# Transposes of the normed row tiles moved from TensorE to VectorE and the DMA rings

### What does this kernel compute?

```python
h = jnp.maximum(_layernorm(x), 0.0)
S = (A + A.T) * 0.5 + I;  dinv = S.sum(1) ** -0.5
x = x + A @ ((dinv[:, None] * S * dinv[None, :]) @ h)        # products one and two
h = jnp.maximum(_layernorm(x), 0.0)                          # the h of the change
q = h @ W_q.T + b_q;  k = h @ W_k.T + b_k;  v = h @ W_v.T + b_v
z = scale * (q @ k.T) * A
z = jnp.where(z == 0.0, -10000.0, z)
x = x + jnp.maximum(jax.nn.softmax(z, axis=1) @ v, 0.0)
```

### Which lines change?

For tiles 0 to 14 TensorE no longer transposes the normed tile. ScalarE's queue moves it in SBUF in four issues of 64 KB into H_blk, which holds groups of 32 rows side by side, and VectorE transposes 32 x 32 blocks of that back into normed (h_turn). Features then stand in another order (partition k of tile a is feature 4k + a), so M_w and the rest take that order too (features, by_feature, by_tile). The halves of h follow three tiles behind the ring instead of one; they and the turn have other places in the lists. Tile 15 stays with TensorE, one step later in the first query group. bv_row shares its place with H_blk and is loaded after phase2; cbias is finished after the first query group.

```diff
+    H_blk = at("H_blk", [P, 4, P], f32, REG_R + 10 * KB + 512)
...
+    def by_feature(tile):
+        return tile.rearrange("p (k a) -> p a k", a=DT)
+    def by_tile(tile):
+        return tile.rearrange("p (a k) -> p a k", a=DT)
+    def features(tile, a):
+        return by_feature(tile)[:, a]
... # SyncE
-            sp.dma_start(bv_row[:, :], b_v.partition_broadcast(P)).then_inc(bias_in, 16)
...
+            sp.wait_ge(h_T, NT - 1)
+            sp.dma_start(bv_row[:, :], b_v.partition_broadcast(P)).then_inc(bv_in, 16)
...
             sp.wait_ge(h_T, NT)
+            sp.wait_ge(hT_lo, NT - 1)
             sp.wait_ge(cbias_ready, 1)
             adj_load(0, 0)
... # TensorE
-                    last = three(Z[a][:, :], w_hi(0, e)[:, rows], w_lo(0, e)[:, rows], w_hi(1, e), w_lo(1, e),
+                    last = three(Z[a][:, :], features(w_hi(0, e), a), features(w_lo(0, e), a), w_hi(1, e), w_lo(1, e),
...
                 for q in range(NQ):
-                    if q == 2 and (not isinstance(m, int) or m >= 1):
-                        transpose_h(m - 1, 1 - j)
                     pe.wait_ge(lo_ready, NQ * m + RING2 + q + 1)
...
-                    last = nc.tensor.transpose(Z[a][:, e * P:(e + 1) * P], w_tile(2, e)[:, a * P:(a + 1) * P], ident[:, :])
+                    last = nc.tensor.transpose(Z[a][:, e * P:(e + 1) * P], features(w_tile(2, e), a), ident[:, :])
...
-                    if a == 2 and isinstance(g, int) and g == 0:
+                    if a == 3 and isinstance(g, int) and g == 0:
                         transpose_h(NT - 1, 1)
... # ScalarE
+            def h_move(m, j):
+                act.wait_ge(norm_ready, m + 1)
+                for b in range(4):
+                    act.dma_start(H_blk[32 * b:32 * b + 32, :, :], normed[:, j, b * P:(b + 1) * P]).then_inc(hblk_in, 16)
...
             def phase2(m, j):
-                for q in range(1, NQ):
-                    a_hi(m, q)
-                if not isinstance(m, int) or m >= 1:
-                    h_hi(m - 1, 1 - j)
+                a_hi(m, 1)
+                if not isinstance(m, int) or m >= 3:
+                    h_hi(m - 3, 1 - j)
+                a_hi(m, 2)
+                a_hi(m, 3)
                 if not isinstance(m, int) or m < NT - 1:
                     a_hi(m + 1, 0)
+                if not isinstance(m, int) or m >= 1:
+                    h_move(m - 1, 1 - j)
... # VectorE, norm1
                 if not isinstance(m, int) or m >= 2:
-                    dve.wait_ge(h_T, m - 1)
+                    dve.wait_ge(hT_lo, m - 1)
+                if not isinstance(m, int) or 1 <= m < NT - 1:
+                    dve.wait_ge(h_T, m)
...
+            def h_turn(m, j):
+                dve.wait_ge(hblk_in, 64 * m + 64)
+                dve.wait_ge(cdot_ready, m + 1)
+                nc.vector.transpose(normed[:, j, :].rearrange("p (a i g) -> p g a i", a=DT, g=4),
+                                    H_blk[:, :, :].rearrange("p g (k a) -> p g a k", a=DT)).then_inc(h_T, 1)
... # VectorE, phase2
                 a_blocks(m, 2, j)
                 a_lo(m, 1)
+                if not isinstance(m, int) or m >= 3:
+                    h_lo(m - 3, 1 - j)
                 if later:
                     stats1(m - 1, 1 - j)
                 a_blocks(m, 3, j)
                 a_lo(m, 2)
+                if not isinstance(m, int) or m >= 2:
+                    h_turn(m - 2, j)
                 if later:
                     norm1(m - 1, 1 - j)
                 if more:
                     a_blocks(m + 1, 0, 1 - j)
                 a_lo(m, 3)
-                if later:
-                    h_lo(m - 1, 1 - j)
                 if more:
                     a_blocks(m + 1, 1, 1 - j)
                     a_lo(m + 1, 0)
... # VectorE, behind phase2
             stats1(NT - 1, 1)
+            h_lo(NT - 3, 1)
             norm1(NT - 1, 1)
-            dve.wait_ge(cdot_ready, NT)
-            nc.vector.tensor_scalar(cbias[:, :], cbias[:, :], c0[:, 0:1], None, ALU.add).then_inc(cbias_ready, 1)
```

More of the change, by code:

```diff
@@ L198, in build @@
         h_T, hT_hi, hT_lo = sem("h_T"), sem("hT_hi"), sem("hT_lo")
+        hblk_in = sem("hblk_in")
+        bv_in = sem("bv_in")
         v_done = sem("v_done")
@@ L438, in m_product @@
             def m_product(a):
-                rows = slice(a * P, (a + 1) * P)
                 for e in range(DT):
-                    last = three(Z[a][:, :], w_hi(0, e)[:, rows], w_lo(0, e)[:, rows], w_hi(1, e), w_lo(1, e),
+                    last = three(Z[a][:, :], features(w_hi(0, e), a), features(w_lo(0, e), a), w_hi(1, e), w_lo(1, e),
                                  e == 0, e == DT - 1)
@@ L462, in transpose_h @@
                 pe.wait_ge(norm_ready, m + 1)
[L463 to L466, removed]
+                pe.wait_ge(wprod_lo, 2 * DT)
+                pe.wait_ge(h_T, m)
                 for a in range(DT):
-                    last = nc.tensor.transpose(Z[j][:, a * P:(a + 1) * P], normed[:, j, a * P:(a + 1) * P], ident[:, :])
+                    last = nc.tensor.transpose(Z[j][:, a * P:(a + 1) * P], features(normed[:, j, :], a), ident[:, :])
                 last.then_inc(h_T, 1)
@@ L706, in _ @@
             u_hi(NT - 1, 1)
+            def h_move(m, j):
+                act.wait_ge(norm_ready, m + 1)
+                for b in range(4):
+                    act.dma_start(H_blk[32 * b:32 * b + 32, :, :], normed[:, j, b * P:(b + 1) * P]).then_inc(hblk_in, 16)
             def h_hi(m, j):
                 act.wait_ge(h_T, m + 1)
-                nc.scalar.activation(HT[:, 0:DT, ds(m * P, P)], Z[j][:, :].rearrange("p (a n) -> p a n", a=DT),
+                turned = Z[j][:, :] if isinstance(m, int) and m == NT - 1 else normed[:, j, :]
+                nc.scalar.activation(HT[:, 0:DT, ds(m * P, P)], turned.rearrange("p (a n) -> p a n", a=DT),
                                      ACT.Relu).then_inc(hT_hi, 1)
             def phase2(m, j):
-                for q in range(1, NQ):
-                    a_hi(m, q)
-                if not isinstance(m, int) or m >= 1:
-                    h_hi(m - 1, 1 - j)
+                a_hi(m, 1)
[3 more added lines that the diff above has]
+                a_hi(m, 3)
                 if not isinstance(m, int) or m < NT - 1:
                     a_hi(m + 1, 0)
+                if not isinstance(m, int) or m >= 1:
+                    h_move(m - 1, 1 - j)
             for a in range(DT):
                 act.wait_ge(wprod_done, a + 1)
-                nc.scalar.activation(M_w[:, 0, a, :], Z[a][:, :], ACT.Copy, scale=SCALE).then_inc(wprod_hi, 1)
+                nc.scalar.activation(by_tile(M_w[:, 0, a, :]), by_feature(Z[a][:, :]), ACT.Copy, scale=SCALE).then_inc(wprod_hi, 1)
                 if a == DT - 2:
@@ L730, in _ @@
                 nc.scalar.activation(WvT[:, 0, a, :], Z[a][:, :], ACT.Copy).then_inc(wprod_hi, 1)
-            for m in range(2):
-                phase2(m, m)
-            with act.Fori(1, NT // 2 - 1) as i:
+            for m in range(4):
+                phase2(m, m % 2)
+            with act.Fori(2, NT // 2 - 1) as i:
                 for j in range(2):
@@ L742, in q_hi @@
                     if a == 2 and isinstance(g, int) and g == 0:
+                        h_hi(NT - 2, 0)
+                    if a == 3 and isinstance(g, int) and g == 0:
                         h_hi(NT - 1, 1)
@@ L746, in q_hi @@
                                          bias=qbias[:, a:a + 1]).then_inc(qt_hi, 1)
+            h_hi(NT - 3, 1)
             def exps(t, j):
@@ L936, in bias_row @@
                 if (n, t) == (0, 0):
-                    dve.wait_ge(bias_in, 48)
+                    dve.wait_ge(bias_in, 32)
                     dve.wait_ge(w_in, 16 * 6)
@@ L1006, in _ @@
             for a in range(DT):
-                blk = slice(a * P, (a + 1) * P)
-                nc.vector.scalar_tensor_tensor(junk[:, blk], TB[0][:, blk], SCALE, ident[:, :], ALU.mult, ALU.mult,
+                nc.vector.scalar_tensor_tensor(junk[:, a * P:(a + 1) * P], features(TB[0][:, :], a), SCALE, ident[:, :],
+                                               ALU.mult, ALU.mult,
                                                accum_out=qbias[:, a:a + 1]).then_inc(wsmall_ready, 1)
@@ L1045, in norm1 @@
                                                accum_out=cbias[:, ds(m, 1)]).then_inc(cdot_ready, 1)
+            def h_turn(m, j):
[3 more added lines that the diff above has]
+                                    H_blk[:, :, :].rearrange("p g (k a) -> p g a k", a=DT)).then_inc(h_T, 1)
             def h_lo(m, j):
                 dve.wait_ge(hT_hi, m + 1)
-                nc.vector.scalar_tensor_tensor(HT[:, DT:2 * DT, ds(m * P, P)], Z[j][:, :].rearrange("p (a n) -> p a n", a=DT),
+                turned = Z[j][:, :] if isinstance(m, int) and m == NT - 1 else normed[:, j, :]
+                nc.vector.scalar_tensor_tensor(HT[:, DT:2 * DT, ds(m * P, P)], turned.rearrange("p (a n) -> p a n", a=DT),
```

(21 more changed lines are left out.)

### Where does the old version spend its time?

One profiled execution on the slowest core, in us unless ns is written; L12 is line 12 of the kernel. 1 busy time (PEld: TensorE's weight loads), 2 busy tenths in 40 slices (PEclk: granted clock), 3 DMA queues, 4 the chain that ended last, 5 costly groups with the idle time before them and its releaser, 6 DMA issues.

```text
span 875.5 us, 11428 instructions
## 1 busy us (share of the span) xinstructions
PE 849.7 (97%) x3894; PEld 711.2 (81%) x3894; DVE 531.2 (61%) x1025; ACT 253.4 (29%) x507; POOL 52.2 (6%) x47
## 2 busy tenths in 40 slices
PE   4898999999999999999999999999999999999998
PEld 4786888888888888888899978887888788887886
DVE  2885533345577777777545386656663766656674
ACT  1544422234232222222212122312222222312242
POOL 0675000000000000000000000000000000000000
PEclk8999999999999999999999999999999999999999
DMA  9960004000377777765200365515555355515571
GB/s 343 387 231 0 1 1 155 1 0 0 50 144 134 134 140 144 140 136 107 89 9 0 68 125 121 119 50 121 121 120 121 68 120 122 117 54 120 121 121 48
DMA packets 166259, 91.95 MB, mean 105 GB/s; under 512 B 135889, under 2 KB 135889, under 8 KB 164177
## 3 DMA queue, kind: packets, MB, share of 16 engines
q1 hardware_dynamic: 166224, 91.51, 45.7%
HBM read 66.33 MB, written 8.39 MB: 85 GB/s over the span
## 4 chain that ended last, share of the span: by engine, by line
PE 81%; DVE 7%; DMA 4%; SPq 3%; issue 2%; ACT 1%; POOL 1%; DVEq 0%; ACTq 0%; POOLq 0%
PE bank L244 26%; PE bank L246 26%; PE bank L245 26%; SPq L255 3%; DVE P_T L831 2%; DMA S<-in_adj 2%; DVE prob L1115 1%; ACT prob L752 1%; DVE ring_lo L836 1%; DMA P_blk<-prob 1%; DMA prob<-in_adj 1%; PE bank L468 1%; POOL H L1251 1%; DVE junk L1120 1%; PE bank L376 1%
## 5 line engine op out<-in xcount | busy, mean ns | idle before, releaser
L244 PE MATMUL bank<-G_hi,ring_hi 128*128 128x512 f32 x256 | 101.9, 398 | 2.3 <-DVE G_lo L896 2.3
L244 PE MATMUL bank<-V,ring_hi 128*128 128x512 f32 x256 | 100.4, 392 | 3.8 <-DVE ring_lo L836 3.8
L244 PE MATMUL bank<-U,ring_hi 128*128 128x512 f32 x256 | 101.3, 396 | 0.2 <-DVE ring_lo L820 0.2
L246 PE MATMUL bank<-U,ring_lo 128*128 128x512 f32 x256 | 99.9, 390 | 0.0
L246 PE MATMUL bank<-G_hi,ring_lo 128*128 128x512 f32 x256 | 99.8, 390 | 0.0
L245 PE MATMUL bank<-U,ring_hi 128*128 128x512 f32 x256 | 99.7, 390 | 0.0
L246 PE MATMUL bank<-V,ring_lo 128*128 128x512 f32 x256 | 99.7, 389 | 0.0
L245 PE MATMUL bank<-G_lo,ring_hi 128*128 128x512 f32 x256 | 99.7, 389 | 0.0
L245 PE MATMUL bank<-V,ring_hi 128*128 128x512 f32 x256 | 99.6, 389 | 0.0
L246 PE MATMUL bank<-HT,q_T 128*128 128x512 f32 x256 | 99.6, 389 | 0.0
L245 PE MATMUL bank<-HT,q_T 128*128 128x512 f32 x256 | 99.6, 389 | 0.0
(11 more groups left out here) (126 smaller groups left out, 1420.7 us busy)
## 6 DMA issues: line engine op xcount, KB each, us to landing
S<-in_adj SPq DMA_DIRECT2D x16, 1024.0 KB, 14.6
A_blk<-in_adj SPq DMA_DIRECT2D x64, 256.0 KB, 4.6
prob<-in_adj SPq DMA_DIRECT2D x16, 1024.0 KB, 4.8
P_blk<-prob SPq DMA_DIRECT2D x60, 256.0 KB, 6.9
H<-in_x SPq DMA_DIRECT2D x4, 1024.0 KB, 14.8
x_in<-in_x SPq DMA_DIRECT2D x16, 256.0 KB, 2.6
x_scratch<-x_out SPq DMA_DIRECT2D x16, 256.0 KB, 2.1
x_in<-x_scratch SPq DMA_DIRECT2D x16, 256.0 KB, 2.7
```

Source lines behind the costliest of these rows:

```text
L244: nc.tensor.matmul(pe_out, hi_l, hi_r, start=first, stop=False)
L246: return nc.tensor.matmul(pe_out, lo_l, hi_r, start=False, stop=last)
```

### How fast was the old version?

| what | before |
|---|---|
| median of 3 runs | 878.35 us (876.83 to 878.75) |
| profiled execution: own time, span | 877.3 us, 875.5 us |
| PE, DVE, ACT busy over the span | 97%, 61%, 29% |
| 274 to 340 us (phase2): PE, DVE, ACT busy, DMA share | 66.0, 49.1, 17.6 us of 66.0; 0.73 |

### Did it help?

The edit cost 0.65% of the run time.

The changed kernel took 884.44 us (median of 6 runs, 883.41 to 886.18) against 878.77 for the kernel before in the same runs: ratio 1.0065, 95% interval 1.0049 to 1.0082, so it is slower by 4 to 7 us. The profiled execution took 885.09 us, with a span of 883.3.

What follows compares the result with a forecast made beforehand. The prediction took TensorE to bound the second adjacency product. At most 6.8 us gained without transposes and 6.5 us of new waiting for VectorE nearly cancel, giving 877.3 us, with a range of 872 to 881.5.

Steps and rivals of the forecast that it cites:

- What TensorE gains: Second adjacency product: dropping four transposes between parts 1 and 2 saves about 0.45 us a tile, at most 6.8 us over fifteen.
- the mechanism: Second product, VectorE: low half of h (0.60 us) and turn (1.03) between low halves of parts 1 and 3 delay TensorE.
- it waits some 0.5 us in each of about 13 tiles: TensorE ahead of part 3 in the second product: VectorE ready at 345.8, wanted at 345.3; 6.5 us lost in all.
- The forecast's own terms: Second product: at most 6.8 us won on TensorE, 6.5 us lost waiting for VectorE, nearly cancelling.
- The turn's price by itself: VectorE's block transpose in the second product: priced like the strided turn of prob, 1.1 us, about 1.03 start to start.
- The forecast's side case: Second product: if VectorE's turn costs only the contiguous one's 0.70 us, the wait is about 0.1 us, some 5 us won.
- The rival for slower: Second product: moved blocks reach H_blk late, rings busy with A_blk; half a us more a tile, about 884 us; slower 0.26.
- That ScalarE has time to issue the moves: Second product: the move runs on the DMA rings and ScalarE has time to issue it; no cost given.
- The tail: bv_row, cbias and the last two tiles of h move into the first query group, where VectorE waits anyway; counted as nothing.

### Why the forecast of no change failed: the right wait, sized at half

- **What TensorE gains.** The forecast took 0.45 us a tile for the four transposes, 6.8 us for 15 tiles. That held and was a little low: tile 1 after the change, in which TensorE waits for nothing, lasts 10.89 us, where a tile before took 11.37, so a tile gains 0.48 us and 15 of them 7.2.
- **The main cause.** VectorE makes the low halves that TensorE's ring needs, four parts a tile. The change put two pieces of work, the turn (VectorE's block transpose of the moved tile) and the low half of h, between the low half of part 1 and that of part 3 of each tile. That stretch of VectorE's list now lasts 8.21 us (342.38 to 350.59 in the tile shown), longer than TensorE's parts leave, and TensorE began part 3 0.76 to 0.91 us late in each of 12 tiles and ran it some 0.13 us longer: these tiles took 11.93 us on average, 1.04 more than the 10.89 of a tile without a wait. 12 x 1.04 = 12.5 us, and 0.7 in two other tiles, are 13.2 us lost; less the 7.2 gained they are the 6.0 us by which the second product grew. This was forecast as the mechanism. Runs that changed what stands in that stretch show it: with the norming's wait for the turn taken away, 0.27 us a tile less, the second product was 3.0 us shorter; with a turn on contiguous operands (h then has its elements in other places), 0.42 less, it was 5.9 shorter; with the low half of h moved out of the stretch, and the moves of 14 of 15 tiles left out so that ScalarE was free, it was 9.1 shorter and the kernel took 876.23 us, while leaving out the moves alone changed nothing (884.23). The last tile, with 0.8 us less in the stretch, was late by 0.17.
- **The step that failed** is the term "it waits some 0.5 us in each of about 13 tiles": the wait was sized at half. It cost 1.04 us in 12 tiles. Its parts: the turn was priced at 1.03 us start to start, after the strided turn of prob that the kernel already had, and took 1.26, because the norming behind it waits for a semaphore that the turn itself raises; without that wait the next start came after 0.99. The low half of h was priced without the wait for ScalarE's copy of the same tile. It began 0.75 us behind the low half of part 1, where x_out before came 0.61 behind it. That is 0.26 us behind the end of the copy; where, with both halves ahead of part 1, VectorE stood idle for the copy, it began 0.27 behind the copy's end. These two make 0.37 of the 0.4 us between 0.5 and 0.90. The rest, 0.13 to 0.17, is in the main TensorE's slower restart, which was not counted. The forecast's own terms, 6.8 us won and 6.5 lost, also leave 0.3 us off the 878.35 measured before, so 878.0 and not the 877.3 that it named.
- **The turn's price by itself** (1.1 us, like the other strided turn) was right: 1.12. The forecast's side case, that a turn as short as the contiguous one would cut the wait to 0.1 us and win 5 us, missed as well: on contiguous operands it took 0.70 us, but part 3 still began 0.43 to 0.48 us late in the tiles 4 to 13 and the kernel took 880.40 us, 1.3 more than before. The same two terms were too small there: the next start came 0.84 us behind the turn's, where 0.63 had been counted, and the low half of h up to 0.76 behind that of part 1. In the change neighbouring fp32 elements lie 16 bytes apart on both sides. The Trainium skill, in SBUF — State Buffer, at the note on cachelines in the section The DMA port swizzle, says that accesses which leave a 16-byte line pay a penalty; the two durations agree with it, though no run here took the strides of one side alone.
- **The rival for slower** was that the moved blocks come too late because the rings are busy. Its time (884) came nearly true by luck, as its reason did not hold: the turn never stood idle for its blocks, and with the moves of 14 of 15 tiles left out the kernel took 884.23 us.
- **That ScalarE has time to issue the moves** was true where the change put the issues and not elsewhere. With both halves of h ahead of part 1 and all moves in place, ScalarE's copy of h stood right behind the issues: it waited 2.41 us in one tile, VectorE waited 1.76 us for it there, and of the 9.1 us that the same places gave with 14 of 15 moves left out, 3.4 came. The kernel took 881.51 us.
- **The tail** was counted as nothing, and the stages behind the second product (phase2) took 447.0 us against 447.5. The strided weight loads of the opening were not counted: they took 310 ns instead of 188. The matmuls of that weight product start 0.235 us apart instead of 0.227, and the time from its first matmul to phase2 went from 14.02 to 14.62 us; no run took the strides away there, so how much of the 0.6 they cost is not shown.

The trace of the kernel after has these loads so (duration in ns, lowest, median and highest):

```profile
L258 PEld LDWEIGHTS bank<-W_r x16: 308/310/312, 233.5 to 245.3; 128*128 128x128 f32 x16
```

### What carries over to other kernels?

When work moves from a full engine to one that is idle a quarter of the time, add up the receiving engine's list between two deliveries that the full engine waits for, start to start, with each wait on the instruction just ahead; a mean busy share says nothing about it. Here the same change of VectorE's work cost 6 us in one place and, with ScalarE free of the issues because 14 of 15 moves were left out, was worth 3 in another; a kernel that has all its moves and these 3 us was not built. An idle stretch can be used only if what the moved work needs is ready by then, and the engine that issues transfers is not free while it issues.

### What did the runs show of the hardware?

- A wait on VectorE for the semaphore of the instruction just ahead of it costs time even though the engine runs in order: 1.26 us from the turn's start to the next start with it, 0.99 without. The Trainium skill, in VectorE: DVE Perf Modes, section The DRAIN you can't avoid, measured that eight copies take as long with a semaphore after each as with one after the last; for this pair, where the second instruction waits for the first, the traces differ, and they decide.
- Four transfers of 64 KB issued by ScalarE held it for 2.59 us in one tile (one took 0.62 us at the median); the activation right behind them began only when they were done, 2.41 us after the end of the activation ahead.
- A restart of TensorE after a wait of 0.7 us cost more than the wait: 0.34 us between the first two starts (338.66 and 339.00) instead of 0.228, and 0.13 us over the 12 matmuls. In the last tile, where it began only 0.17 us late, the first two starts are 0.34 us apart as well (433.41 and 433.75).
